# A two-layer expert kernel: the first layer's tokens split three and five groups instead of four and four, the last groups routed between expert pairs

**Trace summary.** One profiled execution on the slowest core, in us unless ns is written; L12 is line 12 of the kernel. 1 busy time (PEld: TensorE's weight loads), 2 busy tenths in 40 slices (PEclk: granted clock), 3 DMA queues, 4 the chain that ended last, 5 costly groups with the idle time before them and its releaser, 6 DMA issues.

```text
span 725.5 us, 18750 instructions
## 1 busy us (share of the span) xinstructions
PE 504.8 (70%) x6235; PEld 342.5 (47%) x6235; DVE 513.6 (71%) x2557; ACT 311.8 (43%) x602; POOL 337.5 (47%) x341
## 2 busy tenths in 40 slices
PE   3343688997558889888989878667569679977000
PEld 2332566775425455555555545434237457755000
DVE  7787567885768788887888978566516569766622
ACT  1002467875225555554555433233225358665000
POOL 3767555363465455453534222554622410255774
PEclk9999999999869999999999998587777889999555
DMA  9921354553817162635344225110202335544532
GB/s 274 353 93 50 99 167 137 154 157 92 280 42 248 51 220 70 198 107 159 119 145 148 91 69 181 38 36 31 66 23 63 92 103 141 143 140 116 139 82 61
DMA packets 107378, 90.26 MB, mean 124 GB/s; under 512 B 11041, under 2 KB 99618, under 8 KB 106914
## 3 DMA queue, kind: packets, MB, share of 16 engines
q1 hardware_dynamic: 72706, 59.84, 26.6%
q0 software_dynamic: 8192, 16.79, 7.7%
q10 hardware_dynamic: 26400, 12.61, 6.0%
HBM read 47.25 MB, written 41.94 MB: 123 GB/s over the span
## 4 chain that ended last, share of the span: by engine, by line
PE 39%; DVE 22%; issue 12%; POOL 7%; DMA 5%; another core or an unknown queue 5%; ACT 4%; ACTq 2%; SPq 1%; POOLq 0%; DVEq 0%
PE banks L1639 11%; DVE by_token L852 7%; POOL by_token L511 5%; PE banks L1650 4%; PE banks L1627 3%; PE banks L1403 2%; DMA k_stack<-k_by_part 2%; POOL rows_by_expert L567 2%; PE banks L1379 2%; PE banks L1545 2%; PE banks L1353 2%; PE banks L1328 2%; PE banks L1303 2%; DVE st L953 2%
## 5 line engine op out<-in xcount | busy, mean ns | idle before, releaser
L852 DVE CUSTOM_DVE_ANT_0 by_token<-banks,konst_sb 128x128 f32<-128x128 f32 (+1 forms) x512 | 147.0, 352 | 32.5 <-PE banks L1303 24.1
L567 POOL DMA_INDIRECT rows_by_expert<-by_token,posi x120 | 117.7, 981 | 107.1 <-DVE posi L1030 37.8
L1639 PE MATMUL banks<-xT,pT 128*64 128x128 f32 x1536 | 115.2, 291 | 27.3 <-ACT xT L790 12.1
L671 ACT ACTIVATE pT<-banks 128x1536 f32<-128x1536 f32 x64 | 92.8, 1450 | 56.6 <-PE banks L1381 49.1
L1639 PEld LDWEIGHTS banks<-xT,pT 128*64 128x64 f32 x1536 | 88.8, 144 | 49.5 <-issue 36.9
L511 POOL DMA_INDIRECT yg<-results_by_tile,tilepos x64 | 61.7, 964 | 83.0 <-PE banks L1381 43.5
L784 ACT ACTIVATE pT<-w_experts 128x384 f32 x192 | 89.8, 516 | 19.1 <-PE banks L1650 6.3
L511 POOL DMA_INDIRECT by_token<-results_by_tile,tilepos x64 | 61.5, 961 | 71.7 <-DMA results_by_tile<-ysb 42.4
L1197 DVE SCALAR_TENSOR_TENSOR sig<-banks,sig 128x256 f32<-128x256 f32 x96 | 40.4, 420 | 50.0 <-ACT sig L794 43.3
L1650 PE MATMUL banks<-pT,gT 128*64 128x128 f32 x768 | 63.5, 281 | 2.7 <-DVE gT L1200 1.4
L665 ACT ACTIVATE mT<-banks 128x256 bf16<-128x256 f32 x64 | 24.5, 383 | 88.7 <-PE banks L1328 78.8
(11 more groups left out here) (160 smaller groups left out, 1003.7 us busy)
## 6 DMA issues: line engine op xcount, KB each, us to landing
xt<-rows_by_expert SPq DMA_DIRECT2D x192, 64.0 KB
results_by_tile<-ysb ACTq DMA_DIRECT2D x96, 128.0 KB
q_stack<-q_by_part SPq DMA_DIRECT2D x8, 1024.0 KB
k_stack<-k_by_part SPq DMA_DIRECT2D x8, 1024.0 KB
q_by_part<-q_parts SPq DMA_DIRECT2D x16, 384.0 KB, 3.3
k_by_part<-k_parts SPq DMA_DIRECT2D x16, 384.0 KB
x_resident<-in_x SPq DMA_DIRECT2D x8, 256.0 KB, 6.2
w_experts<-in_w_gu SPq DMA_DIRECT2D x1, 2048.0 KB
```

What stands on the lines that cost most here:

```text
L567: pool.indirect_dma_start(out=rows_dram, out_offset=bass.IndirectOffsetOnAxis(ap=posi[:, c:c + 1], axis=0), in_=rows_of(f, q)[:, j // TOPK ...
L671: nc.scalar.activation(pT[:, s % 2, :], banks[:, 3:6, :].rearrange("p a q -> p (a q)"), ACT.Exp, scale=SCALE).then_inc(a_exp, 1)
L852: last = nc.vector.tensor_tensor_reduce(masked[:, (3 * g + qt) * P:(3 * g + 2 * qt + 1) * P], of, lag, 1.0, NEG * NEG_BELOW, ALU.add, ALU. ...
L1639: last = nc.tensor.matmul(bank[2 + k % 2][h * HALF:(h + 1) * HALF, at:at + P], w_tile[:, 2 * k + i, which * F + h * HALF:which * F + (h + ...
```

**Starting point.**

| what | before |
|---|---|
| time, median of 3 runs | 728.18 us (726.51 to 731.05) |
| the profiled execution | 728.0 us, span 725.5 us |
| PE busy | 504.8 us (70%) |
| DVE busy | 513.6 us (71%) |
| ACT busy | 311.8 us (43%) |
| POOL busy | 337.5 us (47%) |
| first layer's first pair, transposes of its rows | at 74.32 us |
| first layer's second side, its first pair | at 130.05 us |

**Computes.**

```python
def moe(x):                                   # x: (4096, 128)
    logits = x @ Wg.T + bg                    # 16 experts
    top_vals, top_idx = top_k(logits, 2)
    rw = softmax(top_vals)
    gate, up = gate_up(x, Wgu[e], bgu[e])     # 128 + 128 for each chosen expert e
    gated = (clip(up, -7, 7) + 1) * min(gate, 7) * sigmoid(1.702 * min(gate, 7))
    return sum over the two e of rw[e] * (gated @ Wd[e] + bd[e])
x = x + 0.5 * moe(layernorm(x))
x = x + attention(layernorm(x))               # 16 sequences of 256, 16 heads of 8, causal
x = x + 0.5 * moe(layernorm(x))
```

**Patch.** In the first layer side 0 gets groups 0 to 2 (40 tiles, 20 pairs) and side 1 groups 3 to 7 (56 tiles, 28 pairs); the second layer keeps four and four. Groups 0 to 4 are routed ahead of the pairs. Groups 5 to 7 are routed in a hook between side 0's pairs, four pairs a group, and side 1's table and both sides' tile positions follow there too. Side 0's pairs of the first layer are unrolled where they were a loop from the third turn on. The statistics of groups 4 to 7 and the adjustment of weights stand at other places of the router's order. Scatters are released by other events: six steps of each routed group, then two or three a pair. SyncE reads side 1's table after side 0's loads instead of before them.

```diff
-QSIDE = NQ // SIDES
+SPLIT = (3, NQ // SIDES)
+LATE = 5
+SIDE_QUADS = [lo_hi for split in SPLIT for lo_hi in ((0, split), (split, NQ))]
+TILES = [(hi - lo) * QUAD * TOPK + E for lo, hi in SIDE_QUADS]
...
-TURNS = TILES // UNROLL
+TURNS = [tiles // UNROLL for tiles in TILES]
+LATE_GROUPS = range(LATE, NQ)
+LATE_END = 4 * len(LATE_GROUPS)
...
                 load_turn(first, 0)
-                if f == 0:
-                    table_of(second)
                 experts(first)
-                if f == 1:
-                    table_of(second)
-                sp.wait_ge(s_scat[1], 16 * TOPK * TSIDE * (f + 1))
+                table_of(second)
+                sp.wait_ge(s_scat[1], 16 * SCATTERS_TO[second])
...
                     scatter(0, range(0, 3))
+                    router_events = (s_xnTp, s_xnT, s_logit, s_mask, s_rank, s_pos)
+                    by_router = [(event, q + 1) for q in range(1, LATE) for event in router_events]
+                    by_pairs = [pace for k in range(1, PAIRS_TO[1]) for pace in [(s_xTp, k)] + [(s_y, k - 3)] * (k > 3) + [(s_xT, k)] * (k % 3 == 0 or k <= 3)]
+                    scatter(0, range(3, 14), by_router[0:11])
                     root(0, len(GROUPS) - 1, *GROUPS[-1])
-                    by_router = [pace for q in range(1, NQ) for pace in [(s_logit, q + 1)] * 2 + [(s_rank, q + 1)] * 3]
-                    by_pairs = [pace for k in range(1, PAIRS) for pace in [(s_xTp, k)] + [(s_y, k - 3)] * (k in (5, 9, 13, 17))]
-                    scatter(0, range(3, 64), by_router + by_pairs[0:61 - len(by_router)])
+                    scatter(0, range(14, 64), (by_router[11:] + by_pairs)[0:50])
...
+                def first_layer(p, t, k):
+                    at = t * DUOS + k
+                    if p == 0 and at % 4 == 0 and at < LATE_END:
+                        evac_xn(0, LATE + at // 4)
+                    if p == 0 and at == LATE_END:
+                        weigh_tokens()
+                    first_pair(p, t, k)
-                    for q in range(NQ):
+                    for q in range(LATE):
                         evac_xn(0, q)
-                    weigh_tokens()
...
-                    for q in range(NQ):
-                        if 0 < q < NQ - 1:
+                    of_group = {3: (0, 1), 4: (2, 3)}
+                    for q in range(LATE):
+                        if 0 < q != 3:
                             normalise(q + 1)
                         read_logits(q)
                         top2(q)
...
-                        if q == 2:
-                            adjust_attention()
-                        if 3 <= q < 7:
-                            adjust(q - 3)
+                        if q == 3:
+                            normalise(q + 1)
+                        for n in of_group.get(q, ()):
+                            adjust(n)
                         read_ranks(q)
                         positions(q)
-                        if q == 0:
-                            spread_of(3)
-                        if q == QSIDE - 1:
-                            table(0)
-                    table(1)
+                        if q == SPLIT[0] - 1:
+                            table(0)
+                        if q == 3 - 1:
+                            spread_of(3)
...
+                def first_layer(p, t, k):
+                    at = t * DUOS + k
+                    if p == 0:
+                        q = LATE + at // 4
+                        if at % 4 == 1 and at < LATE_END:
+                            read_logits(q)
+                            top2(q)
+                        if at % 4 == 2 and at < LATE_END - 4:
+                            normalise(q + 1)
+                        if at % 4 == 0 and 4 <= at <= LATE_END:
+                            read_ranks(q - 1)
+                            positions(q - 1)
+                        if at == 3:
+                            adjust_attention()
+                        if at == LATE_END + 1:
+                            table_counts(1)
+                        if at == LATE_END + 3:
+                            table_rest(1)
+                        if at == LATE_END + 4:
+                            halve_weights()
+                        if at == LATE_END + 5:
+                            in_tiles(0)
+                        if at == LATE_END + 6:
+                            in_tiles(1)
+                    first_pair(p, t, k)
...
+                def first_layer(p, t, k):
+                    at = t * DUOS + k
+                    if p == 0:
+                        q = LATE + at // 4
+                        if at % 4 == 0 and at < LATE_END:
+                            transposes(q)
+                            logits(q)
+                        if at % 4 == 3 and at < LATE_END:
+                            ranks(q)
+                        if at == LATE_END - 1:
+                            counts(1)
+                        if at == LATE_END + 2:
+                            sums(1)
+                    first_pair(p, t, k)
...
         peeled = 2 if p == 1 else 0
-        if p == SIDES:
-            for t in range(TURNS):
+        if p % SIDES == 0:
+            for t in range(TURNS[p]):
                 turn(p, t)
             continue
```

More of the change, by code:

```diff
@@ L35 @@
 SIDES = 2
-QSIDE = NQ // SIDES
[L37 to L40, removed]
+SPLIT = (3, NQ // SIDES)
+LATE = 5
+SIDE_QUADS = [lo_hi for split in SPLIT for lo_hi in ((0, split), (split, NQ))]
+TILES = [(hi - lo) * QUAD * TOPK + E for lo, hi in SIDE_QUADS]
+MOST_TILES = max(TILES)
+REGION = max(hi - lo for lo, hi in SIDE_QUADS) * QUAD * P + P
+TABW = 2 * MOST_TILES
 LAST = C - 1
@@ L43 @@
 DUOS = UNROLL // 2
-TURNS = TILES // UNROLL
-PAIRS = TILES // 2
+TURNS = [tiles // UNROLL for tiles in TILES]
+TURNS_TO = [sum(TURNS[0:p]) for p in range(2 * SIDES + 1)]
+PAIRS_TO = [turns * DUOS for turns in TURNS_TO]
+SCATTERS_TO = [sum((SIDE_QUADS[p][1] - SIDE_QUADS[p][0]) * QUAD * TOPK for p in range(g, 2 * SIDES, SIDES) if p <= last) for last in range(2 * SIDES)
+               for g in (last % SIDES,)]
+LATE_GROUPS = range(LATE, NQ)
+LATE_END = 4 * len(LATE_GROUPS)
 ALPHA, LIMIT, EPS = 1.702, 7.0, 1e-5
@@ L142, in build_block @@
         stack_dram = [[nc.dram_tensor(f"{n}_by_part{i}", (P, PARTS, QUAD * P), BF16, kind="Internal").ap() for i in range(2)] for n in "qk"]
-        results_dram = [nc.dram_tensor(f"results_by_tile{g}", (TILES * P, C), F32, kind="Internal").ap() for g in range(SIDES)]
+        results_dram = [nc.dram_tensor(f"results_by_tile{g}", (MOST_TILES * P, C), F32, kind="Internal").ap() for g in range(SIDES)]
         xs = sb("x_resident", [P, QT + NT, C])
@@ L179, in build_block @@
         mask = sb("mask", [P, NT, E], BF16)
-        macc = sb("macc", [P, NQ + SIDES, E], BF16)
+        macc = sb("macc", [P, 2 * (NQ + SIDES), E], BF16)
         msum = sb("msum", [P, NQ, E])
@@ L186, in build_block @@
         posi = sb("posi", [P, NT * TOPK], I32)
-        ofs = sb("ofs", [P, TSIDE * TOPK])
+        ofs = sb("ofs", [P, max(hi - lo for lo, hi in SIDE_QUADS) * QUAD * TOPK])
         tilepos = sb("tilepos", [P, NT * TOPK], I32)
@@ L255, in rows_of, with side_of, before, late @@
             return by_token[:, at:at + QUAD * C].rearrange("p (n c) -> p n c", c=C)
-        def before(q):
-            return q + q // QSIDE
+        def side_of(f, q):
+            return int(q >= SPLIT[f])
+        def before(f, q):
+            return f * (NQ + SIDES) + q + side_of(f, q)
+        def late(f, q):
+            return f == 0 and q >= LATE
+        def shared_bank(f, q):
+            return f == 1 or late(f, q)
         def xnT_of(f, q):
@@ L263, in turn_bank @@
         def turn_bank(f, q):
-            return bank[7] if merged(f, q) else bank[4 + q % 2] if f == 1 else bank[q % 2]
+            return bank[7] if merged(f, q) else bank[4 + q % 2] if shared_bank(f, q) else bank[q % 2]
         def logits_bank(f, q):
-            return turn_bank(f, q)[:, 0:QUAD * E] if f == 1 else bank[2 + q % 2][:, 0:QUAD * E]
+            return turn_bank(f, q)[:, 0:QUAD * E] if shared_bank(f, q) else bank[2 + q % 2][:, 0:QUAD * E]
         def ranks_bank(f, q):
-            return turn_bank(f, q)[:, QUAD * E:2 * QUAD * E] if f == 1 else bank[4 + q % 2][:, 0:QUAD * E]
+            return turn_bank(f, q)[:, QUAD * E:2 * QUAD * E] if shared_bank(f, q) else bank[4 + q % 2][:, 0:QUAD * E]
         def counts_bank(p):
-            return (bank[6], bank[6], bank[7][:, P:], bank[4][:, P:])[p]
+            return (bank[6], bank[4][:, P:], bank[7][:, P:], bank[4][:, P:])[p]
         def cum_bank(p):
-            return bank[7][:, 0:2 * E] if p < SIDES else counts_bank(p)[:, P + E:P + 3 * E]
+            return bank[7][:, 0:2 * E] if p == 0 else counts_bank(p)[:, P + E:P + 3 * E]
         def router_step(n, first):
@@ L452, in load_turn @@
                     if k % 2 == 0:
```

(118 more changed lines are left out.)

32 lines of the change are left out of this document (15 added, 17 removed).

**Forecast.** The path was taken to run through side 0, then side 1, then attention, with VectorE the fuller engine during side 0. Side 1 starting 16 us sooner, less 8 us, gave 8 us gain: 720.5 us, between 711 and 729.

**Outcome.** The edit cost 2.0% of the run time.

The kernel got slower: 740.55 us (median of 10, 737.17 to 745.57) against 725.38 us for the kernel before (median of 10, 721.66 to 731.05). The ratio, taken over all the runs, is 1.0201, 95% interval 1.0165 to 1.0236. The profiled execution took 741.48 us, its span is 739.5 us, 14.0 us more than before.

What follows compares the result with a forecast made beforehand.

Steps and rivals of the forecast that it cites:

- the length of side 0: First layer, side 0's 20 pairs: 37 us plus 16 us of routing, about 52 us, ending at 113.
- the expected gain: Side 1 starting 16 us sooner, less 8 us for its four more pairs and loop turn: 8 us, all on the path.
- Only 24 scatters stand ahead of the first pair: Side 0's start: 24 scatters ahead instead of 32, first pair at about 61, some 13 us earlier than 74.32.
- Routing between the pairs: Groups 5 to 7 between side 0's pairs: 16 us of routing that VectorE's idle fifth doesn't take up.
- The 20 pairs themselves: Side 0's unrolled pairs at the second side's 1.85 us each: 37 us; before, 24 pairs took 54 us in a rolled loop.
- GpSimd's 37 scatters: Remaining scatters during side 0, 1.26 us apart at best: 47 us, ending near 108 to 112, just about fitting.
- Four more pairs on side 1: Side 1's added pairs cost 7.4 us, plus 1 us for one loop turn's overhead.
- The one way to the other side: Routing stretches every side 0 pair by its three-engine chain; scatters let side 1 in only at 125: about 731 us.

**Why the prediction was wrong.**

The step that failed is the length of side 0. It was forecast as 37 us for the 20 pairs and 16 us of routing, some 52 us; the 37 scatters beside the pairs were priced as a deadline for side 1, and their load on the pairs was put at nothing. Side 0 took 71.4 us up to side 1's first pair (66.40 to 137.80). With the 40 scatters of groups 3 to 7 held back until side 0 was through, its first 20 pairs took 49.75 us instead of 69.57 (one execution). These 19.8 us, 0.54 for each of the 37 scatters that had fallen among the pairs, are the main cause of the miss: they turned the expected gain into a loss. Without them the kernel would have been about 6 us faster than before instead of 14.0 slower (an estimate, 14.0 - 19.8, which leaves out that the scatters must be sent at some time).

Against the kernel before, side 0 grew by 24.9 us, and the scatters are not all of that. Nineteen steps at the undisturbed 1.83 us are 34.8 us; the 15.0 us from there up to 49.75 are the routing that was moved in, which was foreseen, and start-up. The kernel before took 44.67 us for the 20 pairs, so its 24 scatters, its loop and its start-up cost 9.9 at most, and 15.0 + 19.8 - 9.9 is 24.9. Against that stand 7.9 us by which the first pair came sooner and 3.0 us won behind the 20th pair.

Point by point:

- Only 24 scatters stand ahead of the first pair, which was to come at 61, 13 us sooner: right in kind, too large. It came at 66.40, 7.9 us sooner. The statistics of groups 4 to 7 (4.9 us of VectorE) were moved behind the first table, out of a time in which the router stood idle anyway: the changed kernel's VectorE waited 6.43 us until 35.15, and GpSimd's root then came only at 43.99 (21.19 before).

```profile
35.15 0.23 DVE L1034 TENSOR_TENSOR rank<-banks,konst_sb 128x64 f32<-128x64 f32 x1 [6.43 <-remote]
...
43.99 2.93 POOL L570 TENSOR_TENSOR rstd<-veps,neghalf 128x16 f32<-128x16 f32 x1 [7.64 <-DVE veps L978]
```

  With the statistics put back alone, the first pair came at 63.80: 2.6 us of the 5.4 us that were missing.
- Routing between the pairs was to add 16 us to side 0: the size was right (15.0 with the start-up, once the scatters were out of the way), but by luck. It was priced as VectorE's work in full, VectorE being taken for the fuller engine; in the row that was read for it TensorE was fuller (18.24 of 20 us against 16.19). With the top two of groups 5 to 7 worked out twice, which put 5.4 us more of VectorE's work there, side 0 took 68.94 us, no more than without. What routing costs may rather be its chain through three engines: with the logits moved one pair on, side 0 was 6.3 us shorter in one trace, though the kernel's time (737.07 us) shows no clear gain.
- The 20 pairs themselves were to take 37 us, and the old rate (24 pairs in 54 us) was put down to the rolled loop; so the slow pairs gave no hint of the scatters. With all groups routed ahead of the pairs the kernel took 741.33 us with side 0 in a loop and 740.72 unrolled, and in both the pairs ran at 1.83 us from about 6 us after the last scatter on, over the loop's turns too. So the loop alone was not the slow rate. Beside scatters it may have a share: in the kernel before, the steps into the loop's turns (8th to 9th, 12th to 13th and 16th to 17th pair) took 2.88 to 2.94 us, 3.2 of the 9.9 us above, and the others in the loop 1.8 to 2.3. The kernel before with nothing but side 0 unrolled was not run. The Trainium skill, page "Runtime: NRT & Kernel Launch", section "Instruction fetch mechanics", says that a taken branch to a target outside the loaded window forces a fetch before execution goes on, and gives this as one reason why unrolled code is preferred; if the loop's start lay outside, the unrolled run should have gained. Here no gain shows in the time (740.72 against 741.33 us).
- GpSimd's 37 scatters were to fit into the time of side 0 "just about". As a deadline they did: the last went out at 131.23, not at 108 to 112, but the pairs that release them were late too, and side 1 followed side 0's last pair (135.97) by 1.83 us. The load on the pairs is what was missing.
- Four more pairs on side 1 were to cost 7.4 us and a loop turn 1: measured 7.2 (62.27 against 55.04 us).
- The one way to the other side that was named, routing that stretches every pair and lets side 1 in at 125, for 731 us, had the direction and about half of the size; side 1 was let in at 137.80, and the stretch came for the greater part from the scatters.

How a scatter holds the other engines up is not settled. Over the same 20 pairs, ScalarE's waits on something unnamed were 16.0 us beside 37 scatters, 4.0 us beside the 24 of the kernel before, and none with the scatters held; TensorE's gaps within groups that hold no wait were gone then too. The kernel before, from 74 to 122 us:

```profile
ACT pT L784 <- remote: 2.3, 2, 2.0
...
ACT sig L794 <- remote: 1.7, 1, 1.7
```

VectorE's instructions do not get longer (the first one on a gate took 0.42 us with and without). The Trainium skill, page "SBUF — State Buffer", section "Who interferes with whom", states as its single rule that among engines only the port pair of VectorE and GpSimd contends. ScalarE and TensorE were held up here too, so that rule alone does not explain it; instructions that arrive late would, but no run measured their supply by itself. Nor was it tried whether the same 37 scatters cost less when spaced out more evenly. The unequal sides were never timed without the new router order; in the trace the four more pairs of side 1 cost 7.2 us.

A sign of the load stood in the trace before the change, though no run isolates it there. In the second layer of the kernel before, where side 0 was unrolled already, eight scatters went out back to back from 574.37 to 583.20, and beside them one pair took 8.75 us, with its matmuls in pieces:

```profile
578.66 0.38 PE L1627 MATMUL banks<-konst_sb,xt 128*128 128x128 f32 x2
581.49 0.62 PE L1639 MATMUL banks<-xT,pT 128*64 128x128 f32 x6 [2.45 <-issue]
...
587.41 0.69 PE L1627 MATMUL banks<-konst_sb,xt 128*128 128x128 f32 x2
```

**What to carry to other kernels.**

When two stretches of the same loop run at different rates, look for what else is running before blaming the loop: here the pairs reached their full rate within some 6 us of the last scatter. Scatters from GpSimd have to be priced twice, as a queue that must end in time and as a load on the engines beside them, so moving them from an idle stretch into a busy one is not free. The price holds for these scatters and not for every indirect DMA: beside eight gathers of the kernel before (140.88 to 153.22) seven steps of side 1's pairs took 13.9 us, 1.1 more than at 1.83 us each. Statistics that fill a wait should stay in it.

**What the runs showed of the hardware.**

An indirect scatter of 128 rows occupied GpSimd for 0.96 us, and back to back they started 1.26 us apart; 37 of them beside expert pairs cost 19.8 us, with the DMA engines at a share of 0.33.

TensorE's granted clock over side 0's 20 pairs was 1.00 before, 0.85 after and 0.93 with the scatters held, and the same 496 matmuls kept TensorE busy for 49.74 us with the scatters and 42.36 with them held. The work behind a wait can be dearer: in the changed kernel TensorE waited 3.73 us up to 80.05, and the gate and up products at 82.37 then took 1.98 us at a granted clock of 0.50 (1.2 GHz), those at 88.13 took 1.09 us at 1.00 (2.4 GHz):

```profile
80.05 1.88 PE L1587 MATMUL banks<-wg,xnT 128*128 128x16 f32 x8 [3.73 <-ACT xnT L755]
...
82.37 1.98 PE L1695 MATMUL banks<-xT,pT 128*64 128x128 f32 x16
...
88.13 1.09 PE L1695 MATMUL banks<-xT,pT 128*64 128x128 f32 x16
```
